# Two graph layers on one core: where VectorE makes the second group's ranks

### Which function is being tuned?

```python
h = relu(layernorm(x))                              # x: 4096 x 512, adj: 4096 x 4096
# layer 0: attention over the graph, 8 heads of 64
Wh = einsum('nf,hfd->hnd', h, W)
e  = leaky_relu(e_src[:, :, None] + e_dst[:, None, :], 0.2)
att = softmax(where(adj > 0, e, -9e15))
enc = elu(att @ Wh)                                 # 4096 x 512
x = x + mlp4(enc)                                   # 512 -> 256 -> 128 -> 256 -> 512
# layer 1: weights from scores at the given pairs, then an aggregation over neighbours
h = relu(layernorm(x))
x = x + (softmax_over_edges(scores).sum(heads) / 8) @ h
```

### What does the change do?

The call `ranks(1)` stands right behind `scale(0)`, ahead of `exponents(1)`; it stood behind `exponents(1)`. Nothing else is changed.

```diff
             for i in range(TILES + 18):
                 if i < TILES:
                     scale(i)
+                if i == 0:
+                    ranks(1)
                 if i + 1 < TILES:
                     exponents(i + 1)
                 if 1 <= i <= TILES:
                     elu(i - 1)
...
-                if i == 0:
-                    ranks(1)
                 if i == 3:
                     hits_count()
```

### What did one profiled run look like?

The page is one execution under the profiler, slowest core; times in us unless marked ns, Lnnn a source line. Parts: engine busy times, 40 slices in busy tenths (PEclk is TensorE's granted clock), DMA queues, the critical chain, the costliest instruction groups (busy, mean ns, idle before and its releaser), DMA issues. The chain is left out here.

```text
span 967.3 us, 8291 instructions
## 1 busy us (share of the span) xinstructions
PE 619.0 (64%) x2112; PEld 336.9 (35%) x2112; DVE 590.7 (61%) x1575; ACT 284.8 (29%) x590; POOL 581.7 (60%) x571
## 2 busy tenths in 40 slices
PE   3888884777611334899266878794409668286763
PEld 3544442444311332555143445441204223032321
DVE  4589998899958155898437787775133444324331
ACT  4566552556300011335023425344011111101110
POOL 7888830140671477776547777714663777777772
PEclk9998896979855766999597889998659898788887
DMA  9999999899976519775537777614542666556662
GB/s 305 296 350 347 345 365 394 300 332 371 313 210 122 119 38 312 206 210 158 165 94 207 203 206 205 207 44 163 166 116 84 187 202 188 157 158 191 183 184 95
DMA packets 97381, 205.59 MB, mean 213 GB/s; under 512 B 23736, under 2 KB 25525, under 8 KB 97330
## 3 DMA queue, kind: packets, MB, share of 16 engines
q0 software_dynamic: 39008, 110.48, 39.2%
q1 hardware_dynamic: 53714, 85.89, 26.6%
q10 hardware_dynamic: 4608, 8.65, 2.5%
HBM read 183.90 MB, written 28.37 MB: 219 GB/s over the span
## 5 line engine op out<-in xcount | busy, mean ns | idle before, releaser
L1001 POOL DMA_INDIRECT arena<-table,idx_all x188 | 188.2, 1001 | 108.4 <-issue 56.0
L1373 PE MATMUL bank<-arena 128*128 128x512 f32 x312 | 164.0, 685 | 92.2 <-DMA arena<-table,idx_all 65.9
L1043 POOL DMA_INDIRECT arena<-table,idx_all x156 | 157.4, 1009 | 59.7 <-issue 43.3
L1454 DVE FIND_INDEX8 arena<-ones,arena 128x8 uint32<-128x520 f32 x256 | 177.4, 694 | 0.0
L1257 PE MATMUL bank<-arena 128*128 128x512 f32 x256 | 137.2, 685 | 32.1 <-ACT arena L1080 32.1
L1298 PE MATMUL bank<-ident,arena 128*128 128x128 f32 x752 | 94.1, 285 | 66.5 <-DVE arena L1567 66.5
L1373 PEld LDWEIGHTS bank<-arena 128*128 128x128 f32 x312 | 67.0, 222 | 189.1 <-issue 149.0
L1298 PEld LDWEIGHTS bank<-ident,arena 128*128 128x128 f32 x752 | 88.5, 148 | 86.2 <-DVE arena L1567 79.5
L961 POOL DMA_INDIRECT pair_adj<-in_adj_dram,pair_idx x80 | 102.0, 1275 | 25.4 <-issue 24.5
L1748 DVE TENSOR_TENSOR bank<-bank,x_all 128x512 f32<-128x512 f32 x32 | 22.3, 697 | 140.4 <-PE bank L1373 140.3
L1567 DVE TENSOR_TENSOR arena<-arena,bank 128x2048 f32<-128x2048 f32 (+8 forms) x32 | 105.2, 3287 | 1.1
(11 more groups left out here) (212 smaller groups left out, 831.1 us busy)
## 6 DMA issues: line engine op xcount, KB each, us to landing
arena<-in_adj_dram SPq DMA_DIRECT2D x31, 2048.0 KB, 15.7
table<-arena ACTq DMA_DIRECT2D x32, 264.0 KB
x_all<-in_x_dram SPq DMA_DIRECT2D x32, 256.0 KB, 12.4
arena<-table,idx_all POOLq DMA_INDIRECT x344, 3.7
arena<-in_adj_dram SPq DMA_DIRECT2D x2, 1024.0 KB, 6.8
score_dram<-zeros SPq DMA_DIRECT2D x8, 256.0 KB, 5.7
score_in<-score_dram SPq DMA_DIRECT2D x8, 256.0 KB, 3.4
pair_adj<-in_adj_dram,pair_idx POOLq DMA_INDIRECT x80, 6.3
```

The source lines that it names most:

```text
L1001: g.indirect_dma_start(ring[:, at + k, :], None, table0, bass.IndirectOffsetOnAxis(ap=idx_all[:, s, column:column + 1], axis=0), bounds_ch ...
L1043: g.indirect_dma_start(ring[:, RING1[s] + k, 0:D], None, table1, bass.IndirectOffsetOnAxis(ap=idx_all[:, s, k:k + 1], axis=0), bounds_chec ...
L1373: last = mm(bank[t % 4][:], edge_diag[t % 2][:, k, :], ring[:, RING1[t] + k, 0:D], start=(k == 0), stop=(k == caps(t) - 1))
L1454: found_at = v.max_index(found[u][:, g, :], ones8[:], adj_sb[b][:, g, :])
```

### What were the times without the change?

| | before |
|---|---|
| time, median of 3 (lowest to highest) | 968.5 us (967.58 to 969.62) |
| the profiled execution's own time | 969.07 us |
| its span | 967.3 us |
| TensorE (matmul) busy | 619.0 us, 64% |
| VectorE (DVE) busy | 590.7 us, 61% |
| GpSimd (POOL) busy | 581.7 us, 60% |
| ScalarE (ACT) busy | 284.8 us, 29% |
| DMA | 205.59 MB, mean 213 GB/s |

### What happened to the run time?

About level: a run takes 0.48% less time than it did.

| | before | after |
|---|---|---|
| time, median of 7 (lowest to highest) | 971.15 us (967.58 to 972.32) | 965.37 us (964.01 to 968.98) |
| ratio, 95% interval | | 0.9952 (0.9931 to 0.9972) |
| the profiled execution's own time | 969.07 us | 964.01 us |
| its span | 967.3 us | 962.2 us |
| TensorE (matmul) busy | 619.0 us | 606.2 us |

The kernel is faster by 0.48%, with an interval of 0.28 to 0.69%; of 970 us that is 4.7 us, between 2.7 and 6.7. The 968.5 us of before were a median of three runs; with the four taken beside the changed kernel it is 971.15 us. The two medians of the table lie 5.8 us apart, which is inside that interval.

The account below looks back on a forecast made before the run. The second sorted tile, the widest, was taken to set the pace, with ranks delaying its scaling. The sum was 968.5 - 7.2 + 1.3, about 962.6 us, with a range of 960.6 to 965.6.

Parts of the forecast that it names:

- What the change removes: At the second sorted tile, ranks moved into VectorE's 14.07 us idle time let scaling begin at about 295.0, 7.2 us earlier.
- What is given back: SyncE's loads, starting at 287 beside the second tile's last gathers, delay two gathers still to be issued by 1 to 2 us.
- The lead should reach the end: Behind the second tile's scaling, nothing is tied to another clock, so the 7.2 us gain should last to the kernel's end.
- The strongest way to the other side: Second tile's last gather packets wait behind the whole load burst; rows at 300 or later, about 972 us; chance of slower 0.04.

### Why was the prediction right in its direction and off in its size?

**What the change removes: right.** The step said that the ranks stood between the widest tile's exponents and its scaling, that they fit into the 14.07 us in which VectorE had waited for that tile's rows, and that this is worth 7.2 us. In the kernel before, the ranks ran from 294.53 to 302.27 us while ScalarE's exponentials were ready at 295.0. After the change they ran from 277.85 to 285.84, inside the wait. With the ranks moved behind the scaling instead, where nothing else changes ahead of it, scaling began 7.15 us sooner after the tile's last gather (6.50 us instead of 13.65). That is the main cause of the measured 0.48% (0.28 to 0.69%): about 7.2 us of VectorE's work left the path from the tile's rows to their scaling.

**What is given back: the step that failed.** The prediction said "Two gathers of the tile are still to be issued at that time; I take 1 to 2 us for their delay", and 1.3 us stood in the sum. The time and the number of gathers were right (loads from 285.87 us, two of the tile's gathers behind them), but the term is 3.3 us: from the start of the tile's last gather to VectorE's first instruction on it the kernel before took 3.73 us, the changed one 7.02, and 6.94 when run again. With the loads held back until the tile's rows had landed it was 3.83 us, and the kernel took 961.95 us (ratio 0.9918, 0.9886 to 0.9951) against 966.29 us (0.9961, 0.9941 to 0.9981) for the changed kernel beside it. With the weights early and only the diagonal and the node table held back it was still 6.70 us, so the 1280 KB of weights do it. The trace of the kernel before would have let one see the size: the gathers alone filled the DMA engines to 65 to 77%, so about a quarter to a third of them was free; 1280 KB are 1.31 MB, and at the 297 GB/s that the engines moved at 304 to 308 us in the kernel before, when they were nearly full (a share of 0.95) with these same loads, they are 4.4 us of work. From the first load's issue at 285.87 to the time at which the rows would have been there without it (287.92 + 3.73 = 291.65) are 5.8 us, of which 1.3 to 2.0 us are free; the 2.4 to 3.1 us that do not fit are an estimate close to the 3.3 us measured. I had asked how long two gathers would share the engines, and not how much work had been put on them by the time that the last one was done.

By the Trainium skill (page DMA: Bandwidth & Descriptors, section Queues, rings and completion order) a DMA engine goes round between the queues that have work for it, a packet at a time. The trace agrees in that neither kind waited for the other to end: between 286 and 296 us the gathers landed in 6.6 us instead of 3.7, and the last 512 KB of weights in 7.2 instead of 4.6. The gathers' packets themselves took no longer: over these 10 us 611 of them took 73.3% of the 16 engines' time in the kernel before, or 0.19 us each, and 494 of them 51.1% after, or 0.17 us each. So what grew is their wait for an engine.

The sum with the measured term is 7.2 - 3.3 = 3.9 us, and the trace has just that: scaling began 9.74 us behind the tile's last gather, where it had been 13.65.

**"The lead should reach the end": right in the main, but with terms left out.** GpSimd's later wait for ring places is indeed for a sum over rows that it gathered itself, and 3.3 us of lead are left at the end, counted from its first gather. But the lead is changed on the way by TensorE's clock, which the step left out. Counted in the same way it was 5.2 us when GpSimd went on, more than VectorE had gained, since TensorE took longer over the widest tile in the kernel before. These are its rows before, and then after, with the 64 products of the widest tile and the 12 of the next one in one row:

```profile
311.91 11.48 PE L1298 MATMUL bank<-ident,arena 128*128 128x128 f32 x76 [30.71 <-DVE arena L1567]
```

```profile
306.40 10.01 PE L1298 MATMUL bank<-ident,arena 128*128 128x128 f32 x76 [26.44 <-DVE arena L1567]
```

The stretch rows say why: in the kernel after, the granted clock was 0.50 at 304 to 308 us and 0.81 at 308 to 312, with the sum begun at 306.40; in the kernel before it was still 0.50 over all of 312 to 316, the sum having begun at 311.91. Both came after a long pause of TensorE (30.71 and 26.44 us). At the second group's widest tile it was the other way round. TensorE before, and then after:

```profile
480.03 4.52 PE L1309 MATMUL bank<-arena,mlp_w 128*128 128x512 f32 x8
486.90 7.21 PE L1298 MATMUL bank<-ident,arena 128*128 128x128 f32 x64 [2.35 <-DVE arena L1567]
```

```profile
473.62 3.60 PE L1309 MATMUL bank<-arena,mlp_w 128*128 128x512 f32 x8
480.76 8.56 PE L1298 MATMUL bank<-ident,arena 128*128 128x128 f32 x64 [3.54 <-DVE arena L1567]
```

The same 64 products took 7.21 us at a granted clock of 1.00, and 8.56 us where the clock, after a pause of 3.54 us, was 0.54 and 0.60 over 480 to 484. GpSimd's wait there grew by 1.1 us. It goes with the execution and not with the change: the same kernel run again took 7.21 us there, the one with the loads held back 8.87. Another 1.1 us of the lead went in a shorter wait of GpSimd between the two, for TensorE again, which is 4.83 us before and 5.92 after. Of these, 0.9 us are one more such step: TensorE's first eight products of the MLP, behind a pause of 22.2 and 22.3 us, took 5.51 us before and 6.38 after (5.13 to 6.66 in the other four traces), and from their end to that wait the two kernels keep their distance within 0.1 us.

A single pair of traces does not give the lead at the end closely. Counted in the same way, the changed kernel run again led the kernel before by 5.1 us when GpSimd first went on, by 3.3 at its second long wait and by 3.8 at the end; the kernel with the loads held back by 7.1, 4.9 and 2.2; the one with only the small loads held back by 5.6, 3.4 and 2.0; the one with the ranks behind the widest tile's scaling by 8.5, 6.6 and 4.8. In three of the four 1.5 to 2.8 us went behind the second wait, and no run was made to show why. That time won at the scaling reaches the end is shown by the times of many runs, and the share of it that does is open.

**The strongest way to the other side** was that the gathers' last packets stand behind the whole burst, with the rows at 300 us and later. The burst did last that long: the DMA share was 1.95 at 302 to 304 us, 0.82 at 304 to 306 and 0.01 at 306 to 308. But the rows did not stand behind the whole of it: they were there at 294.94, about when the last weights landed (issued at 287.37, 7.2 us to landing), with the small packets of the diagonal and the node table still under way.

**The number.** 962.6 us was forecast, from a start of 968.5, which is 5.9 us or 0.61% less; 0.48% was measured (0.28 to 0.69%). 2.0 us of too small a delay (3.3 instead of 1.3) take the forecast from 5.9 to 3.9 us, or 0.40%. The rest lies within what executions of one kernel differ by: the seven of the changed kernel lie 5 us apart. The two medians beside each other, 971.15 and 965.37 us, are 5.8 us apart; that this is so near to the 5.9 us forecast is luck, as a term of the sum was 2.0 us too small, and in the second set of runs the medians are 3.5 us apart (969.82 and 966.29).

### What carries over to other kernels?

When a piece of work is moved into an engine's wait, look for what is released by its end: here the weights' loads started 16 us earlier with it, into the very gathers that the wait was for, and took back 3.3 of 7.2 us. Size such a collision by work and not by overlap: what the DMA engines have free during the wait, against the bytes that arrive in it. A transfer that isn't needed soon can be tied to the arrival of the data that is; here one more wait of SyncE gave 3.2 us back at the scaling (6.55 instead of 9.74 us behind the gather), and 4.3 us in the median time.

### What was not expected of the hardware?

The granted clock of TensorE makes the same aggregation take different times from one execution to the next. The 64 products of the second group's widest tile took 7.21 us in three of the six profiled executions and 8.56 to 8.87 in the other three, and the 76 of the first group's took 11.48 us before, 11.25 with the loads held back, 10.01 and 10.17 in the two of the changed kernel, and 9.94 with the small loads held back. Both sums end waits of GpSimd, so such a step moves GpSimd's restart, and at 1.3 to 1.7 us it is about a third of what this change is worth. The 76 products are those of the widest tile and of the one behind it.
